# Graph attention: ScalarE forms twelve of 64 exponent blocks, GpSimd half of the codes

**Profiler page.** The page is one execution under the profiler, slowest core; times in us unless marked ns, Lnnn a source line. Parts: engine busy times, 40 slices in busy tenths (PEclk is TensorE's granted clock), DMA queues, the critical chain, the costliest instruction groups (busy, mean ns, idle before and its releaser), DMA issues.

```text
span 1331.3 us, 22342 instructions
## 1 busy us (share of the span) xinstructions
PE 1132.7 (85%) x8986; PEld 459.3 (35%) x9026; DVE 1247.9 (94%) x1318; ACT 1065.6 (80%) x1084; POOL 197.5 (15%) x180
## 2 busy tenths in 40 slices
PE   2526777999899998999898989999899989998997
PEld 1412222333333333334333333333333334433333
DVE  5899999999999999999999999999999988998975
ACT  5867777888798898888888888889778776777865
POOL 0001111111111212012111112122101201120202
PEclk9858898999999999999999999999999999999999
DMA  9598776676666675666666676666555544442000
GB/s 259 219 351 288 287 282 232 235 254 228 227 226 228 241 270 199 227 239 227 236 239 230 226 267 222 216 239 239 208 190 182 171 170 138 177 166 106 11 1 9
DMA packets 55063, 278.28 MB, mean 209 GB/s; under 512 B 21168, under 2 KB 21168, under 8 KB 22192
## 3 DMA queue, kind: packets, MB, share of 16 engines
q1 hardware_dynamic: 53616, 272.66, 58.5%
q0 software_dynamic: 1344, 4.20, 1.0%
HBM read 274.74 MB, written 2.10 MB: 208 GB/s over the span
## 4 chain that ended last, share of the span: by engine, by line
DVE 39%; PE 33%; issue 19%; ACT 8%; DMA 1%; DVEq 0%; POOL 0%; SPq 0%; ACTq 0%; POOLq 0%
DVE dump L630 20%; DVE weights L675 16%; PE acc L863 15%; PE dens L880 9%; PE masked_ps L844 8%; ACT weights L445 4%; ACT codes L431 2%; PE aux L811 1%; ACT codes L399 1%; DMA adj_buf<-in_adj 1%; DVE chunk_max L630 0%; ACT s_rows L405 0%; PE aux L894 0%; DVE full_sums L687 0%; DVE var L568 0%
## 5 line engine op out<-in xcount | busy, mean ns | idle before, releaser
L445 ACT ACTIVATE weights<-weights,s_cols 128x1024 f32<-128x1024 f32 (+3 forms) x600 | 564.1, 963 | 188.2 <-DVE weights L675 183.5
L675 DVE SCALAR_TENSOR_TENSOR weights<-u_rows,v_cols,masked_ps 128x1024 f32<-128x1024 f32 (+3 forms) x600 | 604.8, 1047 | 49.7 <-PE masked_ps L844 43.5
L630 DVE CUSTOM_DVE_ANT_0 dump<-s_rows,codes 128x2048 uint8<-128x2048 bf16 x256 | 596.2, 2329 | 6.2 <-ACT codes L431 5.0
L863 PE MATMUL acc<-weights,ent 128*64 128x512 f32 (+1 forms) x2176 | 520.9, 592 | 53.7 <-ACT weights L445 43.5
L431 ACT ACTIVATE codes<-adj_buf 128x2048 fp8e4<-128x2048 int32 x200 | 378.9, 1897 | 10.6 <-DMA adj_buf<-in_adj 7.4
L844 PE MATMUL masked_ps<-shifts,codes 128*128 128x128 bf16 x4096 | 304.0, 223 | 82.8 <-DVE weights L675 58.7
L844 PEld LDWEIGHTS masked_ps<-shifts,codes 128*128 128x128 fp8e4 x4096 | 237.4, 99 | 356.3 <-DVE weights L675 226.6
L880 PE MATMUL dens<-weights,ones 128*32 128x512 f32 (+1 forms) x2176 | 291.6, 597 | 0.0
L863 PEld LDWEIGHTS acc<-weights,ent 128*64 128x64 f32 x2176 | 130.3, 138 | 241.4 <-issue 141.9
L312 POOL TENSOR_SCALAR codes<-adj_buf 128x2048 uint8<-128x2048 int32 x56 | 106.1, 1894 | 542.1 <-DVE chunk_max L630 370.4
L880 PEld LDWEIGHTS dens<-weights,ones 128*32 128x32 f32 x2176 | 43.4, 109 | 177.4 <-issue 173.2
(11 more groups left out here) (101 smaller groups left out, 294.2 us busy)
## 6 DMA issues: line engine op xcount, KB each, us to landing
adj_buf<-in_adj SPq DMA_DIRECT2D x256, 1024.0 KB, 4.8
ent<-in_L_gnn_entity_embs SPq DMA_DIRECT2D x4, 512.0 KB, 6.7
codes<-in_x SPq DMA_DIRECT2D x4, 512.0 KB, 9.5
x_tile<-in_x POOLq DMA_DIRECT2D x6, 256.0 KB, 6.2
out<-h_tile POOLq DMA_DIRECT2D x6, 256.0 KB, 5.0
x_tile<-in_x POOLq DMA_DIRECT2D x2, 128.0 KB, 4.4
out<-h_tile POOLq DMA_DIRECT2D x2, 128.0 KB, 3.9
x_tile<-in_x POOLq DMA_DIRECT2D x1, 192.0 KB, 6.0
```

Source lines behind the costliest of these rows:

```text
L445: nc.scalar.activation(weights[:, n, cols], weights[:, n, cols], ACT.Exp, bias=s2_cols[:, j:j + 1]).then_inc(weights_ready, 1)
L630: dve.tensor_tensor_reduce(out=dump[:, :], in0=s2_rows[:, c * CH:(c + 1) * CH], in1=codes[:, code_slot(g, c), k, :].bitcast(U8), scale=1.0 ...
L675: dve.scalar_tensor_tensor(out=weights[:, n, cols], in0=u_rows[:, g % 2, 0:w], scalar=v_cols[:, j:j + 1], in1=mask_slot(s), op0=ALU.max, o ...
L863: pe.matmul(acc[odd * F:(odd + 1) * F, w], ent[:, j + odd, 0:F], weights[:, n, cols.start + w.start:cols.start + w.stop], start=(j == 0), ...
```

**Starting point.**

- time, median of 3 runs: 1335.38 us (1334.55 to 1335.62)
- profiled execution: its time, its span: 1333.43 us, 1331.3 us
- TensorE busy (matmul): 1132.7 us, 85%
- VectorE busy: 1247.9 us, 94%
- ScalarE busy: 1065.6 us, 80%
- GpSimd busy: 197.5 us, 15%

**Computes.**

```python
h = jnp.maximum(_layernorm(x, axis=-1), 0.0)
Wh, We = h @ W, entity_embs @ W
scores = (Wh @ a1)[:, None] + (We @ a2)[None, :]
e = jnp.where(scores > 0, scores, 0.2 * scores)
e = jnp.where(adj > 0, e, NEG_BIG)          # NEG_BIG = -9e15
attention = jax.nn.softmax(e, axis=1)
x = x + jax.nn.elu(attention @ entity_embs + h)
```

**Patch.** In eight-tile groups ScalarE forms 12 instead of 8 of the 64 exponents, and now 15 of 64 in the first group, of four tiles. TensorE puts the masks of such a block, and of the block after it, behind the features of the pair in natural order, where it put the later block's first. GpSimd makes the codes of every second instead of every fourth tile from the third group on. The blocks follow their chunks four steps behind instead of two. The diagonal matrices of the row shifts (`shifts`) are made by ScalarE, one activation for each tile, and no longer by one VectorE product. At the end of a group, one matrix product with a folded identity adds the two halves of the sums in place of transposes and VectorE additions; GpSimd adds the sums of rows without neighbours, now as a mean. The diff, cut to its core:

```diff
-    LAG = 2
+    LAG = 4
-    ON_ACT = tuple(2 * n + 1 for n in range(32) if n % 4 == 2)
+    ON_ACT = {8: tuple(j for j in range(5, 64, 4) if j % 16 != 1), 4: tuple(range(5, 64, 4))}
...
         def on_act(s):
             g = s // NJ
-            return s % NJ in ON_ACT and SIZES[g] == GT and SIZES[g + 1] == GT
+            return g + 1 < NG and SIZES[g + 1] == GT and s % NJ in ON_ACT[SIZES[g]]
...
         def on_pool(q):
-            return chunks[q][0] > 0 and chunks[q][2] % 4 == 3
+            g, c, k = chunks[q]
+            return k % 2 == 1 if g > 1 else k % 4 == 3 if g == 1 else False
...
@@ ScalarE @@
-                    act.wait_ge(masked, masks_by(s))
+                    act.wait_ge(masked, s + 1)
...
+            def make_diagonals(g):
+                act.wait_ge(row_step, ROW_STEPS * (g + 1))
+                if g > 1:
+                    act.wait_ge(masked, NJ * (g - 1))
+                for k in range(SIZES[g]):
+                    last = nc.scalar.activation(shifts[:, g % 2, k, :], ident[:, :], ACT.Copy,
+                                                scale=row_shift[:, k:k + 1])
+                last.then_inc(shifts_ready, 1)
...
-                    if on_act(s + 2):
-                        make_relu(s + 2)
+                    for n in (s + 2, s + 4):
+                        if n < NS and on_act(n) and n - s == (2 if HALVES[n // NJ] == 2 else 4):
+                            make_relu(n)
                     later(s)
+                if q + 1 in first_chunk:
+                    make_diagonals(chunks[q][0])
...
@@ VectorE @@
-                dve.wait_ge(row_step, done + 7)
-                dve.tensor_tensor(shifts[:, g % 2, 0:n, :],
-                                  ident[:, :].rearrange("p (o f) -> p o f", o=1).to_broadcast([P, n, P]),
-                                  row_shift[:, 0:n].rearrange("p (t o) -> p t o", o=1).to_broadcast([P, n, P]),
-                                  ALU.mult).then_inc(shifts_ready, 1)
...
-                dve.wait_ge(masked, masks_by(s))
+                dve.wait_ge(masked, s + 1)
...
             def divide(g):
                 n = SIZES[g]
...
-                dve.tensor_tensor(full_sums[:, tiles, 0:F], turned[:, :, 0:F], bare_sums[:, tiles, 0:F],
-                                  ALU.add).then_inc(full_step, 1)
-                dve.wait_ge(full_step, first_full[g] + r + 1)
-                dve.tensor_tensor(full_sums[:, tiles, 0:F], turned[:, :, F:2 * F], full_sums[:, tiles, 0:F],
-                                  ALU.add).then_inc(turn_taken, 1)
...
+                dve.tensor_tensor(y_tile[:, 0:n, :], aux[:, 0:n * F].rearrange("p (t f) -> p t f", f=F),
                                   inv_den[:, 0:n].rearrange("p (t o) -> p t o", o=1).to_broadcast([P, n, F]),
                                   ALU.mult).then_inc(y_ready, 1)
...
@@ TensorE @@
                 for k in range(SIZES[g]):
                     last = pe.matmul(mask_slot(s)[:, k * P:(k + 1) * P], codes[:, code_slot(g, c), k, cols],
-                                     shifts[:, g % 2, k, :], start=not on_act(s),
-                                     stop=not on_act(s) or k % FT == FT - 1 or k == SIZES[g] - 1)
+                                     shifts[:, g % 2, k, :], start=k % FT == 0 and not on_act(s),
+                                     stop=(k % FT == FT - 1 or k == SIZES[g] - 1))
                 last.then_inc(masked, 1)
...
+            def turn_sums(g):
+
+                if g == 0:
+                    pe.wait_ge(fold_ready, 1)
+                pe.wait_ge(den_step, 3 * g + 1)
+                for k in range(SIZES[g]):
+                    last = pe.matmul(aux[:, k * F:(k + 1) * F], u_rows[:, g % 2, k * P:(k + 1) * P], fold[:, :],
+                                     start=True, stop=True)
+                last.then_inc(sums_turned, 1)
...
             for s in range(0, NS, 2):
                 g, j = s // NJ, s % NJ
-                for n in range(begun, masks_ahead(s)):
-                    if on_act(n):
-                        clear_step(n)
-                    elif not on_act(n - 1):
-                        mask_step(n)
-                begun = max(begun, masks_ahead(s))
+                ahead = masks_ahead(s)
+
+                early = ahead
+                if ahead > begun and on_act(ahead - 1):
+                    early = ahead - 1
+                    ahead += HALVES[early // NJ] - 1
+                for n in range(begun, early):
+                    mask_step(n)
+                if early < ahead and early >= begun and on_act(early):
+                    clear_step(early)
                 sum_features(s)
-                if s + 3 < NS and on_act(s + 3):
-                    mask_step(s + 4)
-                    mask_step(s + 3)
+                for n in range(max(begun, early), ahead):
+                    mask_step(n)
+                begun = max(begun, ahead)
                 sum_dens(s)
```

More of the change, by code:

```diff
@@ L94, in graph_attention_kernel @@
         code_max = sb("code_max", [P, GT])
-        edge_byte = sb("edge_byte", [P, GT + 4])
-        edge_sign = sb("edge_sign", [P, GT + 4])
-        row_gap = sb("row_gap", [P, GT])
+        edge_byte = sb("edge_byte", [P, 2 * GT + 4])
+        edge_sign = sb("edge_sign", [P, 2 * GT + 4])
+        edge_least = sb("edge_least", [P, 2 * GT + 4])
+        edge_scaled = sb("edge_scaled", [P, 2 * GT + 4])
         row_max = sb("row_max", [P, GT])
@@ L103, in graph_attention_kernel @@
         den = sb("den", [P, GT])
-        bare_sums = sb("bare_sums", [P, GT, FA])
-        ent_sum = sb("ent_sum", [P, FA])
+        bare_sums = sb("bare_sums", [P, GT, F])
+        ent_mean = sb("ent_mean", [P, FA])
+        fold = sb("fold", [P, F])
         ent_sumT = sb("ent_sumT", [FA, P])
-        full_sums = sb("full_sums", [P, GT, FA])
+        y_tile = sb("y_tile", [P, GT, F])
         inv_den = sb("inv_den", [P, GT])
@@ L159, in graph_attention_kernel @@
         S2_STEPS = 2 * PARTS + 2
-        ROW_STEPS = 7
+        ROW_STEPS = 5
         HALVES = [-(-n // FT) for n in SIZES]
-        ROUNDS = [h + 1 for h in HALVES]
-        first_tile, first_half, first_round, first_full = ([0], [0], [0], [0])
+        first_tile, first_half = [0], [0]
         for n, h in zip(SIZES, HALVES):
@@ L210, in on_act @@
             g = s // NJ
-            return s % NJ in ON_ACT and SIZES[g] == GT and SIZES[g + 1] == GT
-        on_dve = [s for s in range(NS) if not on_act(s)]
+            return g + 1 < NG and SIZES[g + 1] == GT and s % NJ in ON_ACT[SIZES[g]]
         dve_count = [0]
@@ L224, in mask_slot @@
             return masked_ps[:, mask_banks(s)[0] * BANK:mask_banks(s)[0] * BANK + width(s // NJ)]
-        def masks_by(s):
-            return s + 2 if on_act(s) else s if s > 0 and on_act(s - 1) else s + 1
         def masks_ahead(s):
@@ L238, in graph_attention_kernel, with kinds @@
                 users[b] = s
+        def kinds(g):
+            first = 0 if g > 1 else GT if g == 1 else 2 * GT
+            return slice(first, first + SIZES[g])
         def on_pool(q):
-            return chunks[q][0] > 0 and chunks[q][2] % 4 == 3
+            g, c, k = chunks[q]
+            return k % 2 == 1 if g > 1 else k % 4 == 3 if g == 1 else False
         pool_chunks = [q for q in range(NQ) if on_pool(q)]
@@ L295, in _ @@
             pool.wait_ge(edges_ready, 2)
-            for k in range(3, GT, 4):
-                pool.memset(edge_byte[:, k:k + 1], 1.0).then_inc(edges_ready, 1)
-                pool.memset(edge_sign[:, k:k + 1], -1.0 / UNIT).then_inc(edges_ready, 1)
+            for of_pool in (slice(1, GT, 2), slice(GT + 3, 2 * GT, 4)):
+                pool.memset(edge_byte[:, of_pool], 1.0).then_inc(edges_ready, 1)
+                pool.memset(edge_sign[:, of_pool], -1.0 / UNIT).then_inc(edges_ready, 1)
+            pool.wait_ge(edges_ready, 6)
+            pool.tensor_scalar(edge_least[:, :], edge_byte[:, :], 1.0, -0.5, ALU.mult, ALU.add).then_inc(edges_ready, 1)
+            pool.wait_ge(ident_step, 2)
+            pool.tensor_tensor(fold[:, :], ident[:, 0:F], ident[:, F:2 * F], ALU.add).then_inc(fold_ready, 1)
             def wide(ap, g):
@@ L343, in finish @@
                 elif part == 2:
-                    pool.wait_ge(h_step, 3 * g + 1)
+                    pool.wait_ge(h_step, 4 * g + 1)
                     pool.tensor_tensor(h, h, wide(shift, g), ALU.add).then_inc(h_step, 1)
                 elif part == 3:
-                    pool.wait_ge(h_step, 3 * g + 2)
+                    pool.wait_ge(h_step, 4 * g + 2)
                     pool.tensor_scalar(h, h, HIGHEST, 0.0, ALU.min, ALU.max).then_inc(h_step, 1)
                 elif part == 4:
-                    pool.wait_ge(h_step, 3 * g + 3)
+                    pool.wait_ge(h_step, 4 * g + 3)
+                    pool.wait_ge(bare_ready, g + 1)
+                    pool.tensor_tensor(h, h, bare_sums[:, 0:n, :], ALU.add).then_inc(h_step, 1)
+                elif part == 5:
```

(108 more changed lines are left out.)

55 lines of the change are left out of this document (24 added, 31 removed).

**After the run.** Slower: a run takes 0.92% more time than it did.

The changed kernel took 1347.61 us (median of 4 runs, 1345.8 to 1348.25) against 1335.5 us for the kernel before in the same comparison. The ratio is 1.0092, with a 95% interval of 1.0078 to 1.0105: slower by 0.9%. The profiled execution's span is 1345.2 us at a mean granted clock of 0.967 (before: 1331.3 us, 0.96).

What follows compares the result with a forecast made beforehand. VectorE was taken to set the pace in five eight-tile groups, with TensorE's limit close by. About 32 us there plus 11 us in the first group, at most 43, less 6 for new waits, gave 1298 us, range 1278 to 1322 us.

Steps and rivals of the forecast that it cites:

- VectorE's relief: Eight-tile groups: VectorE loses four exponent blocks of 1.274 us and the shift product of 1.22 us, 6.3 us together per group.
- At the same busy share the group falls to about 142 us: Eight-tile groups: from about 148 us each, VectorE's and TensorE's limits meet near 142 us; five groups give about 32 us.
- I take off 6 us for new waits: Around offloaded blocks, whose PSUM bank is held through clear, relu, masks and exponential: 6 us off the at most 43 us gained.
- strongest way to the other side: 35 more blocks each expose TensorE's 1.24 us exponential wait; 43 us return, with GpSimd waits 1345 us; slower: chance 0.11.
- ScalarE gives codes to GpSimd, so neither should become the limit: ScalarE takes relus and diagonals but gives eight more codes per group to GpSimd, 17% busy; neither should become the limit.
- The first group: The four-tile group runs under a busy VectorE too; 15 of its blocks at 0.737 us leave, 11 us.
- The last groups barely move: Groups after 1050 us are bounded by TensorE and barely move.

**Why the prediction was wrong.**

**The main cause.** VectorE was relieved as planned, but then it waited for masks. In an eight-tile group it works 6.0 us less and idles 7.7 us more, so the group takes 148.5 instead of 146.8 us. In the same 285 us of the two kernels it waits 19.2 instead of 3.2 us for masks. The waits have two places, and runs that change one thing show the cause of each.

Inside a group (27 of its 32 pairs of blocks) VectorE idles 6.5 instead of 1.3 us. There the pace passed from VectorE to the in-order chain of TensorE and ScalarE around the offloaded blocks, those whose exponent ScalarE forms. With only the offloads put back from 12 to 8 of 64, VectorE idles 0.8 us there, the 27 pairs take 117.6 instead of 122.0 us, and the changed kernel comes down from 1347.6 to 1338.8 us although VectorE works 18.8 us more in all. With only the offloads raised from 8 to 12, the old kernel's 27 pairs take 124.6 instead of 121.1 us, and it goes from 1335.4 to 1342.2 us.

At the boundary between two groups (the other five pairs) VectorE idles 3.6 instead of 1.0 us. The cause is the lag of four steps, by which the blocks follow their chunks. With only the lag put back to two, VectorE idles 0.6 us there, and the changed kernel takes 1336.0 us. With only the lag raised to four, it idles 2.2 us there in the old kernel where TensorE's granted clock is 1.00, and 4.0 us and more where the clock falls to 0.89 and below; that kernel takes 1359.8 us.

**VectorE's relief: right.** The prediction had 6.3 us less VectorE work in a group; 6.0 us were measured. TensorE was to come to 136 to 138 us of work per group and came to 136.7 us.

**"At the same busy share the group falls to about 142 us": this step failed.** The prediction took both engines as filling their time once the other was relieved, up to the 96.9% that TensorE reaches in late groups. Those groups have no offloaded block. With twelve of them a group took 148.5 us, VectorE at 93% and TensorE at 92%. A pair of blocks passes TensorE in 3.86 us when nothing is waited for; the pair behind an offloaded block took 5.15 us. Of the 1.29 us, 0.60 are waits for ScalarE's two exponentials, and 0.62 are eight masks that the clear has pushed out of the pair before. An offloaded block frees VectorE for 1.27 us. Where TensorE's chain decides, that is no gain. The sum was also a little high by itself: the group before took 146.8 and not 148 us, so that five groups at 142 us would have given 24 and not 32 us.

**The lag of four steps: put at nothing.** No term of the prediction's sum stands for it. It cost 11.6 us in the changed kernel and 24.4 us in the old one, there in part through TensorE's clock. With the lag of two, all the rest of the change together was worth nothing: 1336.0 against 1335.4 us.

**"I take off 6 us for new waits": much too small.** Waits were counted as a remainder, though 33 waits of 1.24 us stood in the profile. The prediction's strongest way to the other side had each further offloaded block expose such a wait, which took the time to 1345 us. That part of the mechanism was right: in the same 600 us there were 48 waits, 58.3 us, instead of 33, 40.8 us. That 1345 lies near the measured 1347.6 us is in part luck, since it had no loss at the boundaries and counted 15 such waits in the first group, which became shorter.

**"ScalarE gives codes to GpSimd, so neither should become the limit": right by busy share, wrong by order.** ScalarE's share fell from 86 to 79% in the stretch from 300 to 400 us, but one of its remaining conversions of matrix rows to codes, 1.89 us, stood just ahead of an offloaded block's exponential. With the same amount of conversions, but GpSimd taking the even instead of the odd tiles, the pair took 4.79 us and the kernel 1330.2 us. Only 5.5 us of that gain came in the five groups with offloaded blocks, because there another collision ate it: GpSimd's conversion overlapped a column maximum, which took 3.07 instead of 2.28 us. With the lag of two the same collision kept VectorE full, its maxima at 2.58 instead of 2.30 us on average.

**The first group: in part right.** 11 us were to be gained there; it ended 4.4 us earlier.

**"The last groups barely move": wrong.** The two groups after those with offloads took 6.8 us more. With a lag of two instead of four 3.5 us of this came back. In the old kernel the lag of four alone made the same two groups 7.8 us longer. The diagonals on ScalarE are not the cause of the loss: with them back on VectorE the kernel took 1356.6 us.

**What stays open.** By place the 13.9 us of span are known: 4.2 inside the five groups with offloads, 7.0 at their boundaries, 6.8 in the two groups after them, 4.4 less in the first group, and 0.3 after all these. By parts of the change they can't be given as a sum. Eight offloads and a lag of two together gave 1356.3 us, more than either alone, because VectorE is full at that alignment; there twelve offloads are better than eight by 20 us. So the price of an offload holds for its alignment only. What makes VectorE wait longer at a boundary with the lag of four was not taken apart. A kernel in which neither ScalarE's conversion precedes the offloaded exponential nor GpSimd's meets a maximum was not tried.

**What to carry to other kernels.**

Work that is moved off a full engine pays only until the chain around the moved work becomes the limit. Before counting on it, take one unit of the program (here a pair of blocks) from the timeline, note its time without waits and its time with the moved work, and compare the difference with what the full engine is spared. Where several engines run interleaved queues, see what stands in each queue directly ahead of the awaited instruction: a shift by one chunk, with no change in work, was worth 17 us here. Undo parts singly and also together, since a part's gain may hold at one alignment only.

**What the hardware showed that I had not expected.**

VectorE's column maximum, which reads two SBUF operands, is lengthened by GpSimd's conversion and the exponent, which reads one from SBUF and one from PSUM, is not. In the kernel with a lag of two, between 520 and 805 us, 19 maxima that overlapped a conversion by more than 0.3 us averaged 3.07 us and the other 42 averaged 2.35 us. (Six of these, of 2.56 to 3.12 us, met another GpSimd operation.) In the changed kernel 88 exponents overlapped a conversion by at least 1 us, and none took more than the usual 1.28 us. Tiny instructions are hit too: the operation that forms the row maximum, on 128x8 elements, takes 0.22 us alone and 1.80 us where a conversion has begun 0.1 us before it. In the changed kernel this happens at nearly every group boundary (durations min/median/max in ns):

```profile
L673 DVE SCALAR_TENSOR_TENSOR row_max<-code_max,s_scale,edge_scaled x10: 221/1798/1812, 90.3 to 1282.2; 128x8 f32<-128x8 f32 x6, 128x4 f32<-128x4 f32 x2, 128x6 f32<-128x6 f32 x1, 128x2 f32<-128x2 f32 x1
```

The Trainium skill, "SBUF — State Buffer", section "Who interferes with whom", says that VectorE's second pair of SBUF ports is shared with GpSimd and is given out as an exclusive lock. These rows agree: the tiny operation ends with the conversion, the maximum is lengthened by 0.79 us where 0.93 us of the conversion remain, and the operation with a PSUM input is not held.
